# Packing the keys of all eight head pairs in six transfers of 375 KB, behind the old key scores and ahead of the context load

**Profile.** The page is one execution under the profiler, slowest core; times in us unless marked ns, Lnnn a source line. Parts: engine busy times, 40 slices in busy tenths (PEclk is TensorE's granted clock), DMA queues, the critical chain, the costliest instruction groups (busy, mean ns, idle before and its releaser), DMA issues. The chain is left out here.

```text
span 2507.7 us, 77402 instructions
## 1 busy us (share of the span) xinstructions
PE 2267.9 (90%) x30996; PEld 1570.3 (63%) x30996; DVE 1529.9 (61%) x4479; ACT 1351.8 (54%) x2346; POOL 819.9 (33%) x686
## 2 busy tenths in 40 slices
PE   4899999999999999799696898898889898897998
PEld 2576677767767777588543666666666666664554
DVE  3676666667766666377445666666667666673222
ACT  1466666666666666323222666666666666664443
POOL 4455555555555553055103222222222222210000
PEclk7999999999999999799686999999999999998999
DMA  5555555656555554100003454444544444431000
GB/s 154 129 143 136 133 132 140 145 145 147 143 140 132 133 138 98 31 1 0 17 1 91 118 120 110 100 106 111 124 108 100 112 121 114 102 88 68 1 0 15
DMA packets 86930, 247.46 MB, mean 99 GB/s; under 512 B 17488, under 2 KB 19344, under 8 KB 86288
## 3 DMA queue, kind: packets, MB, share of 16 engines
q1 hardware_dynamic: 86672, 243.43, 39.7%
HBM read 91.92 MB, written 0.92 MB: 37 GB/s over the span
## 5 line engine op out<-in xcount | busy, mean ns | idle before, releaser
L828 DVE CUSTOM_DVE_ANT_0 p_scratch<-p_row_ps,p_maskb 128x500 f32<-128x500 f32 x768 | 503.1, 674 | 253.3 <-issue 244.4
L830 DVE TENSOR_REDUCE p_mxp<-p_row_ps 128x1 f32<-128x500 f32 x768 | 495.7, 674 | 203.6 <-PE p_row_ps L556 202.8
L579 PEld LDWEIGHTS p_sT_ps<-p_qpack,p_kpack 128*128 128x128 bf16 (+1 forms) x6144 | 444.1, 101 | 219.5 <-issue 59.1
L556 PE MATMUL p_row_ps<-p_kpack,p_qpack 128*128 128x500 bf16 x1536 | 552.3, 384 | 30.5 <-DVE p_mxp L830 14.4
L579 PE MATMUL p_sT_ps<-p_qpack,p_kpack 128*128 128x112 bf16 (+1 forms) x6144 | 554.5, 215 | 5.0 <-ACT p_qpack L748 2.1
L720 ACT ACTIVATE p_pT<-p_sT_ps 128x896 f32<-128x896 f32 x512 | 468.4, 915 | 59.1 <-PE p_sT_ps L579 52.4
L465 POOL TENSOR_TENSOR p_kpart<-p_krest,p_zero 128x500 bf16<-128x500 f32 x192 | 196.6, 1024 | 723.8 <-DVE p_krest L853 723.5
L595 PE MATMUL p_pv_ps<-p_pT,p_vx 128*32 128x112 f32 (+1 forms) x12288 | 409.2, 265 | 4.8 <-issue 3.9
L595 PEld LDWEIGHTS p_pv_ps<-p_pT,p_vx 128*32 128x32 f32 (+1 forms) x12288 | 289.1, 111 | 47.6 <-issue 6.9
L512 PE MATMUL p_m_ps<-x_ctxT,x_wk 128*128 128x500 f32 x384 | 211.4, 634 | 98.1 <-DVE p_krest L853 84.7
L575 PE MATMUL p_sT_ps<-p_pen,identb 128*128 128x448 bf16 (+2 forms) x1024 | 285.2, 307 | 3.2 <-ACT p_qpack L748 1.9
(11 more groups left out here) (208 smaller groups left out, 2518.6 us busy)
## 6 DMA issues: line engine op xcount, KB each, us to landing
p_kpack<-p_kpart SPq DMA_DIRECT2D x768, 187.5 KB, 4.7
x_ctxT<-in_ctxT SPq DMA_DIRECT2D x60, 750.0 KB, 8.5
p_maskb<-in_mask SPq DMA_DIRECT2D x64, 328.1 KB
p_maskT<-in_maskT SPq DMA_DIRECT2D x32, 336.0 KB, 8.1
e_w<-in_w SPq DMA_DIRECT2D x2, 2048.0 KB, 11.1
x_ctxT<-in_ctxT SPq DMA_DIRECT2D x2, 1500.0 KB, 6.1
p_kpack<-p_ones SPq DMA_DIRECT2D x8, 375.0 KB, 5.9
p_qsel<-in_qsel SPq DMA_DIRECT2D x1, 1536.0 KB, 6.6
```

Of the source, the lines that this page charges most:

```text
L556: pe.matmul(row_ps[:, (SB * t + k) % 2, 0:SW], qpack[:, s, t, :, :].rearrange("x h q -> x (h q)"), kpack[:, s, t, k * SW:(k + 1) * SW], st ...
L579: mm = pe.matmul(sT_ps[0:m, k, c:c + ROWS].rearrange("x (h q) -> x h q", q=T), kpack[:, s, t, j * KC:j * KC + m], qpack[:, s, t, :, 0:T], ...
L828: dve.tensor_tensor_reduce(scratch[:, turn, :], bank, maskb[:, s, k * SW:(k + 1) * SW].bitcast(F32), 1.0, -3.0e38, ALU.add, ALU.max, mxp[: ...
L830: dve.tensor_reduce(mxp[:, t, k:k + 1], bank, AX.X, ALU.max).then_inc(s_taken, 1)
```

**Timings so far.**

| what | value |
|---|---|
| time, median of 3 runs | 2509.62 us (2504.19 to 2511.39) |
| the profiled execution's own time | 2509.46 us |
| its span | 2507.7 us |
| mean granted TensorE clock | 0.952 |
| PE busy, share of the span | 2267.9 us, 90% |
| DVE busy | 1529.9 us, 61% |
| ACT busy | 1351.8 us, 54% |
| `kpack` <- `kpart` transfers | 768 of 187.5 KB, median 4.7 us from issue to landing |
| `ctxT` transfers in the batches | 60 of 750 KB, median 8.5 us |

**Reference program.**

```python
x = x + tanh(g_xattn[0]) * L0_xattn(layernorm(x), ctx, ctx, mask, ...)   # masked
x = x + tanh(g_ffn[0])   * L0_ffn(layernorm(x), ...)
x = x + tanh(g_xattn[1]) * L1_xattn(layernorm(x), ctx, ctx, ...)         # unmasked
x = x + tanh(g_ffn[1])   * L1_ffn(layernorm(x), ...)

def xattn(query, key, value, mask):          # key = value = ctx, 32 x 1500 x 128
    q, k, v = split(query @ qw.T + qb), split(key @ kw.T + kb), split(value @ vw.T + vb)
    scores = einsum('bhqd,bhkd->bhqk', q * DH ** -0.5, k)
    scores = where(mask == 0, -1e9, scores)
    out = einsum('bhqk,bhkd->bhqd', softmax(scores, -1), v)
    return merge(out) @ ow.T + ob
```

**Patch.**

`KEY_ORDER` makes the rows of the key projection run by head, channel and pair over all 128 partitions, where they ran so within each half. A slot of `kpack` is then filled for all eight pairs by one transfer. For the keys of batch b+1 all six wait for the end of the key scores of batch b-1, which read the same buffer; the context load follows them.

```diff
-KEY_ORDER = np.arange(C).reshape(2, PAIRS // 2, 2, DH).transpose(0, 2, 3, 1).reshape(C)
+KEY_ORDER = np.arange(C).reshape(PAIRS, 2, DH).transpose(1, 2, 0).reshape(C)
...
-        kpack_dma = [[sem(f"kpack_dma{s}{h}") for h in range(2)] for s in range(2)]
+        kpack_dma = [sem(f"kpack_dma{s}") for s in range(2)]
...
-            def pack_keys(s, half):
+            def pack_keys(s):
                 for x in PACK_ORDER:
-                    sp.dma_start(kpack[x:C:8, s, half * HALF:(half + 1) * HALF, :],
-                                 kpart[half * C // 2:(half + 1) * C // 2, K_PART[x - 2], :]).then_inc(kpack_dma[s][half], 16)
+                    sp.dma_start(kpack[x:C:8, s, :, :], kpart[:, K_PART[x - 2], :]).then_inc(kpack_dma[s], 16)
...
             sp.wait_ge(k2_ready, SB)
-            pack_keys(0, 0)
-            pack_keys(0, 1)
+            pack_keys(0)
...
                     sp.wait_ge(k2_ready, SB * (b + 2))
-                    pack_keys(1 - s, 0)
+                    if not first:
+                        sp.wait_ge(t_done, 2 * PAIRS * b)
+                    pack_keys(1 - s)
                 if not final_pair:
                     sp.wait_ge(v_done, SB * (b + 1))
                     load_context(b + 2, s)
-                if not last:
-                    if not first:
-                        sp.wait_ge(t_done, 2 * PAIRS * b)
-                    pack_keys(1 - s, 1)
...
-            over_batches(sp, batch)
+            every_batch(batch)
...
-                if t % HALF == 0 and k == 0:
-                    pe.wait_ge(kpack_dma[s][t // HALF], 16 * SLOTS * (i + 1))
+                if t == 0 and k == 0:
+                    pe.wait_ge(kpack_dma[s], 16 * SLOTS * (i + 1))
...
-                    for half in range(2):
-                        act.wait_ge(kpack_dma[s][half], count)
+                    act.wait_ge(kpack_dma[s], count)
```

**Estimate beforehand.** The prediction took TensorE, waiting each batch for the late pack and context, as the bound: 2510 + 109 (masked layer) + 28 (unmasked layer), about 2647 us. It predicted 2645 us, range 2565 to 2710.

**After the run.** Change in run time: +13.3%.

| kernel | median us | ratio to the kernel before (95% interval) |
|---|---|---|
| before | 2510.51 (2504.19 to 2516.57) | 1 |
| changed | 2844.54 (2838.76 to 2846.70) | 1.1327 (1.1294 to 1.136) |

The changed kernel is slower by 334 us. It was forecast to be slower, at 2645 us, and the time lies beyond the range of 2565 to 2710. The page of the changed kernel begins with these lines: the span, the busy time of each engine, its tenths over 40 slices, the granted clock, the DMA share and the queue's volume.

A forecast was written before the change was run, and what follows sets the result against it.

The forecast's parts named there:

- Direction and the two waits: Both cross-attention layers: TensorE waits for pack and context released after the old key scores; fewer issues save nothing; slower, chance 0.88.
- 14.6 us from the release to the context: Both cross-attention layers: 3.07 MB at 232 GB/s take 13.2 us, plus 1.4 us for start and last landing.
- The lower clock: TensorE after each stall: a lower granted clock could add to the forecast time; no size given.
- 0.9 us a batch in the unmasked layer, 28 us: Unmasked cross-attention layer: net loss after 4.4 us new idle time, less most of the old waits of 0.82 and 2.73 us.
- the new wait: Unmasked layer: TensorE, ready at 1731.3, idles 4.4 us until the context lands at 1735.7.
- the offset: Unmasked layer: old waits of 0.82 and 2.73 us mostly go, as the pack is complete at the batch's start.
- 109 us in the masked layer: Masked cross-attention layer: context lands at 364.9, projection due at 361.4; TensorE loses 3.5 us a batch over 31 batches.
- The way to the other side: Both layers: context after some 11.5 us; masked loses 0.5, unmasked gains 2.2 us a batch; about 2457 us; faster, chance 0.08.

**Why the kernel is slower, and what the prediction missed.**

The main cause of the 334 us is shown: the whole pack starts only when the old key scores are done, and the context follows it, so transfers that take 15 to 17.5 us to land have only 10 to 11 us of work over them. What sticks out is idle time of TensorE (220 us more than before), and the lower clock behind that idle time (the same matmuls took 114.5 us more). With the late start of the first half alone the kernel took 2731.5 us (+217), with the context behind the pack alone 2572.7 us (+58), with both 2836.0 us, against 2844.5 us for the change. With three of the six key slots left unpacked, and the order of the change otherwise kept, it took 2397.4 us. The two edits add up to more together than apart (+322 in place of 275 us), likely since a context that is last costs more where the pack is late.

Point by point:

- **Direction and the two waits: right.** The prediction had TensorE wait at the start of a batch for pack and context behind a release at the end of the old key scores, and no gain from fewer issues. The trace has both waits, and with twelve small transfers in the same order the kernel took 2836.0 us, inside the noise of the merged ones.
- **14.6 us from the release to the context: too short.** The sum took 3.07 MB at 232 GB/s, plus 1.4 us for start and last landing, an estimate that no row stood behind. Measured were 16.6 us in the masked turn shown (409.99 to 426.62), and the rate was not the miss: 3.89 MB moved in it at 234 GB/s. The masks of the next batch, issued behind the context, shared the DMA engines with it, some 0.8 MB that the sum left out. Without masks the unmasked turn took 15.6 us (1911.52 to 1927.11); all but 0.05 MB moved in the 12.5 us from 1912.7 to 1925.2, so start and last landing took about 3.1 us there and not 1.4. No run separates what the masks alone cost. The kernel before could have said so: there ScalarE's wait for the pack ended 16.7 us after the pack's first issue (317.48 to 334.20), with the context and masks in the same queue.
- **The lower clock: named, but given no term of the sum, and this is the largest miss.** The prediction said that a lower granted clock "could add to it". It added some 115 to 128 us. The same matmuls were busy for 114.5 us longer than before; and with TensorE kept busy by matmuls that nobody reads, and no transfer sooner, the time fell by 128 us, from 2844.5 to 2716.6, and the granted clock in the wait stayed at 1.00 where it had been 0.50. The 128 us may hold a little that the kernel before lost already: its unmasked layer had a mean clock of 0.98, and this run 1.00. In the turns shown 2.1 us of it were lost behind the stall (20.1 us from projection to release in place of 18.0). The Trainium skill, "TensorE: Matmul & The Clock Gate", section "HAM oscillation — how this bites in real kernels", describes a loop that pays this in every turn, because each wait for a transfer drops the clock again; by that rule the sum needed a term for each batch, and the trace agrees, with 0.50 from 425 to 431 us in the turn shown.
- **0.9 us a batch in the unmasked layer, 28 us: far too little; measured 126 us.** Of these 60 are the clock, since with TensorE kept busy the layer lost 66. The waits come to 78 us more, 76.2 before and 154.4 after, or 2.5 us a batch and not 0.9. One part is the new wait, 5.0 us a batch where 4.4 were forecast. The other is the offset: the old waits did go, as said (the one for the key chain fell from 64.6 to 4.3 us), but they were worth 2.5 us a batch on the mean. The prediction took 3.55 us from a single turn of 30.4 us, where the layer's mean turn is 27.7 us (858.5 over 31).
- **109 us in the masked layer: measured 204 us.** Waiting of 3.5 us a batch was the right kind of loss. With TensorE kept busy the layer lost 144 us: that is the waiting, 35 us above the forecast. The landing priced 2 us short would alone make it 50 to 60 us above. Two other errors took part of that back by luck: a turn before took 29.5 us on the mean of the first 29, not the 28.85 us of the turn used, and the last two turns of a layer lose next to nothing, where the prediction let all 31 lose. The other 60 us are the clock.
- **The way to the other side, larger transfers at 300 GB/s or more: did not come.** While the pack was moving (413 to 422 us), the changed kernel's queue ran at 207 to 226 GB/s with a DMA share above 1.0.

So of the 334 us some 115 to 128 are the lower clock and some 206 to 220 the waiting: the first pair is the longer busy time and the gain of the run with TensorE kept busy, the second what that run still lost and the added idle time of the trace. Not tried was the merged pack with an early start, which needs a third pack buffer, nor the written-out queue program alone; the latter is contained in the run with the context last, so unless something there offsets it, it costs at most that run's 58 us.

**What to carry to other kernels.**

When a transfer in a loop is moved behind a release, compare its full time from first issue to last landing, read from such a turn of the old trace, with the work that is left over it. A mean rate times the bytes one has in mind falls short where other transfers (here the masks) move in the same time. If the difference makes TensorE stand idle for microseconds in every turn, give the lower clock behind the stall a term of its own; here it was 2 us a turn beside 5 us of idle time. Fewer and larger transfers of the same bytes were worth nothing here, with the DMA engines already full: 2844.5 us with six, 2836.0 us with twelve in the same order.

**What the runs showed of the hardware.**

The pack, copies within SBUF in rows of 3000 bytes, ran at 207 to 226 GB/s with a DMA share above 1.0 in transfers of 375 KB, and at 215 GB/s with a share of 0.96 in transfers of 187.5 KB (the kernel with both edits and twelve transfers, 410 to 413 us). The slice of 422 to 425 us, when as much as the pack's volume had already passed and the context and the next masks were moving, from HBM, ran at 367 GB/s with a share of 1.02. So here a byte of the pack cost more time than a byte of the context; no run moved one kind alone.

The kernel before paid for the landing of the pack too, above all in its unmasked layer, where TensorE waited 76 us: with 1.15 MB less a batch, and the order of the change, that layer took 762 us in place of 858.5, and both layers settled into turns of nearly equal length, 28.9 and 24.9 us, in which TensorE hardly waits.

Extra work made the changed kernel faster: nineteen matmuls a batch without a use, placed in the waits, took 128 us off. The Trainium skill, "TensorE: Matmul & The Clock Gate", section "What's actually happening", gives the clock's two states as 1.2 GHz when idle and 2.4 GHz when busy, and this trace agrees with its 0.50 and 1.00: the first key projection behind the stall took 1.20 us at 0.50, and one takes 0.58 us at 1.00. The shortest, the median and the longest of the six projections of that turn, in ns:

```profile
L508 PE MATMUL p_m_ps<-x_ctxT,x_wk x6: 582/582/1202, 426.6 to 437.4; 128*128 128x500 f32 x6
```
